# Shared FFN in fp32 with stationary weights, batch-wise routing, and eight experts left in fp32

### What does this kernel compute?

```
def _L0_xattn_ref(input, weight, bias):
    x_dq = _fp8_quant_dequant(input)
    w_dq = _fp8_quant_dequant(weight)
    return jnp.einsum('bmk,bkn->bmn', x_dq, w_dq) + bias

def _L0_ffn_ref(x, gate_w, w1, w2, w3, sw1, sw2, sw3):
    t = x.reshape(-1, DIM)
    scores = jax.nn.softmax(t @ gate_w.T, axis=-1)
    weights, indices = jax.lax.top_k(scores, TOP_K)          # 2 of 16
    for e in range(N_EXPERTS):
        w_e = jnp.sum(jnp.where(indices == e, weights, 0.0), axis=-1)
        y = y + _swiglu(t, w1[e], w3[e], w2[e]) * w_e[:, None]   # silu(t@w1.T) * (t@w3.T) @ w2.T
    return y + _swiglu(t, sw1, sw3, sw2)

x = x + _L0_xattn_ref(_layernorm(x), ctx_2048, mask)     # scales: 448 / amax of the whole array
x = x + _L0_ffn_ref(_layernorm(x), ...)
```

### What was edited?

The shared FFN leaves the scheme of tiles. Its weights stay in fp32, are loaded as one block and are the stationary operand of the upward products; the moving operand is x^T of a whole batch (256 tokens), kept in SBUF in fp32 from the turning that the gate needs as well. Twelve such products (four batches, three row blocks of 128, 128 and 96) and four downward ones are placed between attention, turning, gate and prefix counts. The gate runs in fp32 too. Routing is done batch by batch: top-2 on the logits, slots from the ranks so far, and four row writes for each batch. Ranks past the first 128 of an expert get a slot out of bounds in that pass; when all counts are known, a second pass of 14 row writes places them. The softmax weights are worked out after the last routed tile. Routed tiles 0 to 7 use their expert's fp32 weights directly and without high and low parts; those experts are split later, for the overflow tiles. The front is reordered: ScalarE normalises, VectorE does all of the context's rounding, with 16-bit terms, and the context comes in two loads.

```diff
+PLAIN = 8
+LATE_POOL = 9
...
+EXPERTS = tuple(range(PLAIN, E)) + tuple(range(PLAIN))
+HI_ORDER = tuple(2 * e + h for e in EXPERTS for h in range(2))
+LO_ON_POOL = (16, 17, 18, 19, 12, 13, 14, 15)
+LO_POOL_FIRST = 4
+LO_ON_DVE = tuple(k for k in HI_ORDER if k not in LO_ON_POOL)
+LO_AT = {-1: 1, **{s: 2 for s in range(0, 8)}, **{s: 1 for s in range(8, 15)}}
+HI_AT = {**{s: 2 for s in range(0, 8)}, **{s: 1 for s in range(8, 14)}}
...
         def split_lo(eng, k):
+            eng.wait_ge(w_hi_made, HI_ORDER.index(k) + 1)
+            if k // 2 < PLAIN:
+                eng.wait_ge(y_done, k // 2 + 1)
             lo, hi0 = main_cols(k)
             hi = slice(hi0, hi0 + lo.stop - lo.start)
             last = eng.tensor_tensor(w_lo[:, lo], lo_raw[:, lo], w_hi[:, hi].bitcast(F32), ALU.subtract)
             if k % 2 == 1:
+                st = stack_cols(k // 2)
+                last = eng.tensor_tensor(w_hi[:, st], hi_raw[:, st], stack_hi[:, stack_tmp(k), :].bitcast(F32), ALU.subtract)
             last.then_inc(w_lo_made_v if k in LO_ON_DVE else w_lo_made, 1)
...
+            def place_batch(b):
+                pool.wait_ge(slots_made, b + 1)
+                for i in (2 * b, 2 * b + 1):
+                    for k in range(TOPK):
+                        place(i, k)
+            def spill(q):
+                i, k = 1 + q // TOPK, q % TOPK
+                pool.indirect_dma_start(x_slots, bass.IndirectOffsetOnAxis(ap=spill_i[:, q:q + 1], axis=0),
+                                        r1[:, i, :], None, bounds_check=MAXT * P - 1, oob_is_err=False).then_inc(x_spilled, 16)
...
+            split_lo(g, LO_ON_POOL[0])
+            root(B)
+            split_lo(g, LO_ON_POOL[1])
+            root(B + 1)
+            split_lo(g, LO_ON_POOL[2])
...
+            place_batch(0)
+            root(B + 2)
+            place_batch(1)
+            root(B + 3)
+            place_batch(2)
+            place_batch(3)
+            pool.wait_ge(spill_made, 1)
+            for b in range(B):
+                pool.wait_ge(x_placed[b], 16 * 2 * TOPK)
+            for q in range(TOPK * (NT - 1) - 6):
+                spill(q)
+            split_lo(g, LO_ON_POOL[3])
             for j in range(MAXT):
                 scatter(j)
+                if j < 6:
+                    spill(TOPK * (NT - 1) - 6 + j)
+                if 0 <= j - LATE_POOL < len(LO_ON_POOL) - LO_POOL_FIRST:
+                    split_lo(g, LO_ON_POOL[LO_POOL_FIRST + j - LATE_POOL])
...
+            def normalise(n):
+                b = n % B
+                act.wait_ge(norm_ready, n + 1)
+                for i in (2 * b, 2 * b + 1):
+                    to = y_norm[:, i * D:(i + 1) * D] if n < B else r1[:, i, 0:D]
+                    a.activation(to, x1[:, i, :], ACT.Identity, scale=rstd[:, i:i + 1], bias=shift[:, i:i + 1]) \
+                        .then_inc(y_made if n < B else t_made, 1)
...
+            def keep_xT(i):
+                act.wait_ge(xT_in_psum, i + 1)
+                b, h = i // 2, i % 2
+                a.activation(xT_all[:, b, :, h * P:(h + 1) * P], xT_ps[i % 2][:, 0:D].rearrange("p (c s) -> p c s", c=DC),
+                             ACT.Copy).then_inc(xT_made, 1)
+            def shared_silu(n):
+                act.wait_ge(su_done, n + 1)
+                if n >= HRING:
+                    act.wait_ge(sd_done, (n - HRING) // SHK + 1)
+                m = SHC[n % SHK]
+                a.activation(h_plain[0:m, sh_slot(n), :], up_ps[n % 2][0:m, 0:S], ACT.Silu).then_inc(sh_silu, 1)
...
             def step(s):
+                if exists(s + 2):
+                    n = s + 2
+                    act.wait_ge(tile_in_psum, n + 1)
+                    if n >= 2:
+                        act.wait_ge(up_done, n - 1)
+                    to = x_plain[:, n % 2, :] if plain(n) else xT_hi[:, n % 2, :]
+                    a.activation(to, xT_ps[n % 2][:, 0:D], ACT.Copy).then_inc(xT_hi_made, 1)
                 if exists(s + 1):
                     act.wait_ge(up_done, s + 2)
                     if s >= 1:
                         act.wait_ge(h_made, s)
+                    a.activation(sil[:, (s + 1) % 2, :], up_ps[(s + 1) % 2][:, 0:INTER], ACT.Silu).then_inc(silu_made, 1)
                 if exists(s):
                     act.wait_ge(hT_in_psum, s + 1)
                     if s >= 2:
                         act.wait_ge(y_done, s - 1)
+                    to = h_plain[:, s % 2, :] if plain(s) else hT_hi[:, s % 2, :]
+                    a.activation(to, hT_ps[:, 0:D], ACT.Copy).then_inc(hT_hi_made, 1)
+                if exists(s - 1):
+                    j = s - 1
+                    act.wait_ge(y_done, j + 1)
                     if j >= YSLOT:
                         act.wait_ge(y_scattered[j % YSLOT], 16 * (j // YSLOT))
+                    a.activation(yo[:, j % YSLOT, :], y_ps[j % 2][:, 0:D], ACT.Copy).then_inc(y_copied, 1)
                 split_some(HI_AT.get(s, 0))
...
             def attend(b):
                 dve.wait_ge(mask_added[b], 16)
                 dve.wait_ge(att_done, b + 1)
                 xb = x1[:, 2 * b:2 * b + 2, :].rearrange("p h d -> p (h d)")
+                last = v.scalar_tensor_tensor(xb, att_ps[b % 2][:, :], dequant, xb, ALU.mult, ALU.add)
+                last.then_inc(attended, 1)
+                dve.wait_ge(attended, b + 1)
                 moments(B + b)
...
+            def shared_mul(n):
+                dve.wait_ge(sh_silu, n + 1)
+                m = SHC[n % SHK]
+                h = h_plain[0:m, sh_slot(n), :]
+                v.tensor_tensor(h, h, up_ps[n % 2][0:m, S:2 * S], ALU.mult).then_inc(sh_made, 1)
+            def add_z(b):
+                dve.wait_ge(sd_done, b + 1)
+                xb = x1[:, 2 * b:2 * b + 2, :].rearrange("p h d -> p (h d)")
+                v.tensor_tensor(xb, xb, z_ps[:, :], ALU.add).then_inc(z_added, 1)
...
+            def choose(b):
+                tiles = (2 * b, 2 * b + 1)
+                c = slice(2 * b, 2 * b + 2)
+                dve.wait_ge(gate_done, 2 * b + 2)
+                v.tensor_copy(logits[:, c, :], logits_ps[:, c, :]).then_inc(logits_kept, 1)
+                dve.wait_ge(logits_kept, b + 1)
+                for i in tiles:
+                    last = v.max(top[:, i, :], logits[:, i, :])
                 link(last)
+                for i in tiles:
+                    last = v.max_index(top_e[:, i, :], top[:, i, :], logits[:, i, :])
                 link(last)
+                if b == 0:
+                    dve.wait_ge(consts_made, 2)
+                link(v.tensor_tensor(picked[:, c, :, :], iota_e.unsqueeze(1).unsqueeze(1).broadcast_to([P, 2, TOPK, E]),
+                                     top_e[:, c, 0:TOPK].unsqueeze(3).broadcast_to([P, 2, TOPK, E]), ALU.is_equal))
+                v.tensor_tensor(chosen[:, c, :], picked[:, c, 0, :], picked[:, c, 1, :], ALU.add).then_inc(chosen_made, 1)
+            def slots(b):
+                dve.wait_ge(prefix_done, b + 1)
+                c = slice(2 * b, 2 * b + 2)
+                v.tensor_copy(rank[:, c, :], rank_ps[:, c, :]).then_inc(ranks_kept, 1)
+                dve.wait_ge(ranks_kept, b + 1)
+                v.tensor_scalar(away[:, c, :], rank[:, c, :], float(P), NOWHERE, ALU.is_ge, ALU.mult)
+                link(v.tensor_tensor(placed[:, c, :], rank[:, c, :], first_slot.unsqueeze(1).broadcast_to([P, 2, E]), ALU.add))
+                link(v.tensor_tensor(placed[:, c, :], placed[:, c, :], away[:, c, :], ALU.add))
+                link(v.tensor_tensor(pair_t[:, c, :, :], placed[:, c, :].unsqueeze(2).broadcast_to([P, 2, TOPK, E]),
+                                     picked[:, c, :, :], ALU.mult))
+                link(v.tensor_reduce(posf[:, c, :], pair_t[:, c, :, :], AX.X, ALU.add))
+                v.tensor_copy(r1[:, c, D + 1], posf[:, c, 0])
+                v.tensor_copy(pos_i[:, 4 * b:4 * b + 4], posf[:, c, :].rearrange("p i k -> p (i k)")).then_inc(slots_made, 1)
...
+            def spill_slots():
+                dve.wait_ge(count_done, 1)
...
+                for b in range(B):
+                    dve.wait_ge(x_placed[b], 16 * 2 * TOPK)
+                v.tensor_tensor(r1[:, rest, D + 1], posf[:, rest, 0], spillf[:, :, 0], ALU.min)
+                v.tensor_copy(spill_i, spillf.rearrange("p i k -> p (i k)")).then_inc(spill_made, 1)
...
+                if exists(s + 2):
+                    n = s + 2
+                    dve.wait_ge(slot_loaded[n % XSLOT], 16 * (n // XSLOT + 1))
+                    v.tensor_scalar(dest_of[:, n:n + 1], xg[:, n % XSLOT, D + 1:D + 2], slot_id[:, n:n + 1],
+                                    xg[:, n % XSLOT, D:D + 1], ALU.not_equal, ALU.add).then_inc(dest_made, 1)
+                    if not plain(n):
+                        dve.wait_ge(xT_hi_made, n + 1)
+                        v.tensor_tensor(xT_lo[:, n % 2, :], xT_ps[n % 2][:, 0:D], xT_hi[:, n % 2, :].bitcast(F32),
+                                        ALU.subtract).then_inc(xT_split, 1)
...
```

(301 more changed lines are left out.)

776 lines of the change are left out of this document (263 added, 513 removed).

### Where does the old version spend its time?

One profiled execution on the slowest core, in us unless ns is written; L12 is line 12 of the kernel. 1 busy time (PEld: TensorE's weight loads), 2 busy tenths in 40 slices (PEclk: granted clock), 3 DMA queues, 4 the chain that ended last, 5 costly groups with the idle time before them and its releaser, 6 DMA issues.

```text
span 189.0 us, 2980 instructions
## 1 busy us (share of the span) xinstructions
PE 122.6 (65%) x782; PEld 111.4 (59%) x782; DVE 135.1 (71%) x418; ACT 101.2 (54%) x268; POOL 105.5 (56%) x130
## 2 busy tenths in 40 slices
PE   0034420335667755999999886999999999982000
PEld 0022110114466645999998875989999999981000
DVE  2288999999971777489999999656666656640275
ACT  3037448466669911246787667675666666651000
POOL 5216899659980004787804679998645544546000
PEclk9999999999999975699999999999999999999555
DMA  5999999999960000232242222434434232000683
GB/s 167 360 394 394 404 316 315 283 257 395 397 257 3 0 0 28 90 107 96 99 114 56 61 79 60 128 99 133 130 125 138 81 87 71 2 0 2 241 300 125
DMA packets 17105, 30.20 MB, mean 160 GB/s; under 512 B 2748, under 2 KB 11327, under 8 KB 17089
## 3 DMA queue, kind: packets, MB, share of 16 engines
q1 hardware_dynamic: 13744, 24.76, 38.2%
q0 software_dynamic: 3344, 5.26, 10.3%
HBM read 20.55 MB, written 11.43 MB: 169 GB/s over the span
## 4 chain that ended last, share of the span: by engine, by line
PE 40%; DVE 32%; DMA 9%; issue 8%; ACT 7%; POOL 1%; SPq 1%; POOLq 0%; DVEq 0%; ACTq 0%
PE bank L973 19%; PE bank L982 5%; DMA r<-context_dram 4%; DMA lo_raw<-y_pairs 4%; PE bank L889 4%; ACT w_hi L439 4%; DVE r L640 3%; PE bank L994 2%; PE bank L999 2%; DVE mc_buf L648 2%; PE bank L998 2%; PE bank L996 2%; PE bank L995 2%; DVE xT_lo L666 2%; DVE r L601 2%
## 5 line engine op out<-in xcount | busy, mean ns | idle before, releaser
L408 POOL DMA_INDIRECT y_pairs<-mx_buf,smalli x31 | 30.7, 991 | 21.9 <-DVE smalli L815 16.3
L973 PE MATMUL bank<-w_hi,xT_hi 128*128 128x352 f32 (+1 forms) x94 | 35.5, 377 | 3.5 <-DVE xT_lo L666 3.5
L973 PE MATMUL bank<-w_hi,xT_lo 128*128 128x352 f32 (+1 forms) x94 | 31.8, 338 | 0.0
L973 PE MATMUL bank<-w_lo,xT_hi 128*128 128x352 f32 (+1 forms) x94 | 31.8, 338 | 0.0
L275 POOL TENSOR_TENSOR w_lo<-lo_raw,w_hi 128x608 fp32r<-128x608 f32 (+1 forms) x20 | 26.1, 1317 | 9.4 <-ACT w_hi L439 9.4
L546 ACT ACTIVATE r<-bank 128x176 f32<-128x176 f32 x47 | 14.8, 315 | 26.9 <-PE bank L973 26.9
L666 DVE TENSOR_TENSOR xT_lo<-bank,xT_hi 128x256 fp32r<-128x256 f32 x45 | 18.7, 419 | 13.6 <-ACT xT_hi L506 13.5
L401 POOL DMA_INDIRECT x_slots<-r,smalli x16 | 16.3, 1020 | 21.6 <-DVE smalli L784 17.0
L822 DVE TENSOR_TENSOR r<-r,bank 128x176 f32<-128x176 f32 x47 | 15.7, 335 | 13.0 <-ACT r L546 12.6
L889 PE MATMUL bank<-ident,r 128*128 128x128 f32 x90 | 19.7, 307 | 4.8 <-ACT r L512 4.8
L982 PE MATMUL bank<-ident,r 128*128 128x128 f32 x94 | 18.5, 279 | 6.1 <-DVE hT_lo L827 3.3
(11 more groups left out here) (130 smaller groups left out, 315.6 us busy)
## 6 DMA issues: line engine op xcount, KB each, us to landing
lo_raw<-weights_dram SPq DMA_DIRECT2D x18, 480.0 KB, 9.9
x_slots<-lo_raw SPq DMA_DIRECT2D x1, 4112.0 KB, 24.1
r<-x_slots SPq DMA_DIRECT2D x31, 128.5 KB, 2.1
hi_raw<-weights_dram SPq DMA_DIRECT2D x18, 128.0 KB, 10.5
lo_raw<-y_pairs SPq DMA_DIRECT2D x4, 512.0 KB, 5.6
x<-x_dram SPq DMA_DIRECT2D x4, 256.0 KB, 5.3
r<-context_dram SPq DMA_DIRECT2D x1, 1024.0 KB, 7.5
x<-mask_dram POOLq DMA_DIRECT2D x4, 256.0 KB, 13.9
```

What stands on the lines that cost most here:

```text
L408: pool.indirect_dma_start(y_dram, bass.IndirectOffsetOnAxis(ap=dest_of[:, j:j + 1], axis=0), yo[:, j % YSLOT, :], None, bounds_check=TOPK ...
L973: last = mm(up_ps[n % 2][:, 0:UP], a[:, x, c * P:(c + 1) * P], wt[:, bass.ds(e * row + c * UP, UP)], start=(q == 0), stop=(q == 3 * DC - 1))
```

### What were the times without the change?

| what | value |
|---|---|
| median of 3 runs | 190.31 us (189.35 to 191.14) |
| profiled execution, its own time | 190.76 us |
| span in the profile | 189.0 us |
| busy TensorE, VectorE | 122.6 us (65%), 135.1 us (71%) |
| busy ScalarE, GpSimd | 101.2 us (54%), 105.5 us (56%) |
| chain that ended last | TensorE 40%, VectorE 32%, DMA 9%, issue 8%, ScalarE 7% |
| mean granted TensorE clock | 0.934 of full |

### Did it help?

The kernel now needs 4.3% more time.

The changed kernel takes 199.24 us (197.19 to 200.33, 4 runs) against 190.38 in the same comparison: a ratio of 1.0433, 95% interval 1.0334 to 1.0532. It is slower. The profiled execution took 200.33 us; its span is 198.5 us, 9.5 more than before. It was the slowest of the four: the fastest took 3.1 us less.

The account below looks back on a forecast made before the run. It took the front as bound by VectorE, split routed tiles by TensorE and plain ones by ScalarE. First routed tile at 77 us, plus 24, 47 and 3, gave 151; 21 of tail made 172 us, range 161 to 183.

Parts of the forecast that it names:

- the start of the routed stage: Shared FFN work starts at about 36 us under the VectorE-bound front; its end and the first routed tile at 77 us.
- the head start: Before the routed stage: first routed tile at 77 us rather than 110, 33 us earlier than in the kernel before.
- The base: The kernel before, as the prediction read it: shared FFN about 72 to 109 us, first routed tile at 110 us.
- The sum: Whole kernel: first routed tile at 77 us, then 24, 47 and 3 us to 151, plus 21 us of tail, 172 us.
- The named way to slower: Shared stretch: TensorE at lower clock, shared work 62 us instead of 31, first routed tile 108, end 203 us; slower 0.04.
- The length of the routed stage: Routed tiles after 77 us: eight plain tiles 24 us, 23 split tiles 47, filling 3, ending at 151 us.
- filling: Routed stage: 3 us added to the time of the routed tiles.
- the eight fp32 tiles: First routed tiles: 3.0 us each, set by ScalarE, which splits one expert per tile, against TensorE's 2.5; 24 us in all.
- The 23 split tiles: Routed tiles after the first eight: 47 us, from almost 2.0 us a tile, bound by TensorE, in the kernel before.
- the 21 us of tail: End of the kernel: scatter, reload of the pairs, mix and store, 21 us from 168 us before, left alone by the change.
- The price of the shared products: Shared FFN on TensorE: 0.44 us per call of 256 columns, 48 calls up and 24 down, 31 us.

### Why was the prediction wrong?

The forecast was 172 us; the kernel took 199.24, 4% slower than the 190.38 before. Two things have to be explained: why it is slower than before, and why it misses the forecast.

**The main cause of the slowdown is the splitting of the first eight experts, which the change postpones into the routed stage.** ScalarE copies each routed result out of PSUM once. These copies run from 109.6 to 181.9 us (72.3 us) where they ran from 108.8 to 171.7 (62.9). Of the 9.4 us more, 7.6 lie in four steps, from tile 11 to tile 15, which take 15.6 us instead of 8; the other 1.7 lie in the fp32 tiles. In those steps VectorE and GpSimd split weights at the same time, a split on VectorE takes 1.93 us instead of 0.78, and TensorE waits 3.7 us for the last one before the first overflow tile. The last of the four steps is slow by the clock: shortly after that wait TensorE's granted clock was 0.50 from 149 to 152 us, its lower level, and with TensorE busy throughout the step took 3.0 us. With the postponed splitting left out and all else kept, the stage takes 64.4 us and the kernel 190.36, the time before the change.

The Trainium skill ("SBUF — State Buffer", section "Who interferes with whom") says that a VectorE instruction with two SBUF inputs contends with a GpSimd instruction that reads SBUF. The trace agrees: GpSimd's split ran from 141.80 to 143.30, VectorE's began at 142.04 and ended at 143.97, 0.67 us after GpSimd's. The six pieces that VectorE split from 135.9 to 147.1 us took 7.9 us, against 3.4 at the durations seen shortly before (0.78, 0.52 and 0.42). No run splits there on one engine alone, so how much of the 7.6 us the collision costs, and how much the work itself, is not shown.

**The step that failed in the forecast is the start of the routed stage.** I let the shared work start at 36 us, under a front bound by VectorE's work, and put its end, and the first routed tile, at 77 us, 41 us later. It did start at 34.5, but the first tile's first product starts at 103.8, 26.8 us late. That is nearly the whole miss, since the length that I forecast for the rest came out right, if by luck. From 30 to 104 us VectorE worked only 35.9 of 74 us: the stretch is a chain of short waits through engines that each keep their order. Two delays in it were shown.

- GpSimd's 0.7 us root for the second layernorm stands behind four row writes of an earlier batch, twice. VectorE waited 13.2 us. With only these roots moved ahead the first copy came 13.0 us earlier and the kernel took 189.75 us, 9.5 less. Some 3 of the 13.0 us were there before either wait, so about 10 belong to the order.
- The shared products stand in TensorE's order between gate, ranks and turning. I had priced them at 31 us; they held TensorE for 43.7, much of it at a lower clock (0.84 of full on average from 30 to 104 us). With most of their work left out, and the order kept, the first copy came 12.6 us earlier and the kernel took 187.04 us.
- With both (and one more swap, of the last batch's slots, whose own effect stays open) the first copy came 24.3 us earlier, the first routed product started at 77.6 us, and the kernel took 175.23 us. Order and products ate the head start in about equal parts. Only the order can be won back without leaving work out, and that alone brought the kernel level with the one before; no run joins it with leaving out the late splitting.

**The base was misread as well.** I took the first routed tile before to start at 110 us, from the pieces that the chain happened to show. Its first product starts at 101.5 us, 7.4 ahead of its copy; from here to the end follow the products of exactly 31 tiles:

```profile
101.48 0.41 PE L973 MATMUL bank<-w_hi,xT_hi 128*128 128x352 f32 x1
```

The sum did not use that start, but the head start that it promised over the kernel before was 33 us where 77 us would have given 24.5.

**The named way to slower came near in its number, with a mechanism that was right only in part.** It had the shared work at 62 us, the first tile at 108 and the end at 203, by TensorE at its lower clock. Lower clocks were there: 8 records of an upward product took 3.4 us around 78 us, in a stretch granted 0.70 on average, and 1.98 at 97 us, granted 1.00. But the shared products took 43.7 us and not 62, and about 10 us of the delay were GpSimd's order.

**The length of the routed stage came out right by luck.** I forecast 74 us from the first routed tile to the point 21 us ahead of the end; from 103.8 to 177.5 it was 73.7. Three errors cancel. For filling and the eight fp32 tiles I had 27 us, with ScalarE's splitting setting 3.0 us a tile; up to the copy of tile 7 they took 25.5, at 2.83 us a tile, and still take 2.83 when the splitting in them is left out and ScalarE idles, so TensorE sets them. The 23 split tiles I priced at 2.0 each, 47 us; from the copy of tile 7 to that of tile 30 they took 52.6, because of the splitting above. And the 21 us of tail begin 4.4 us ahead of the last copy, which the sum counted twice. The tail itself was 16.6 us from the last copy against 17.3, nearly unchanged as assumed.

**The price of the shared products was right for the higher clock only.** At the rate seen around 95 us they would take 12 x 1.9 + 4 x 2.8 = 34 us, near the 31 forecast. The 43.7 us that they took are 12.7 more than the forecast.

### What carries over to other kernels?

When work is moved forward into a stretch that looks idle, ask what stands ahead of each short, critical instruction in its engine's queue: here a root of 0.7 us behind four row writes kept VectorE waiting 6.7 us once and 6.5 us a second time. When preparation is postponed, find the first consumer that waits for all of it, and see which engines will do it at the same time. A stage's start is read from an instruction that only this stage issues, not from the pieces that the critical chain happens to show.

### What did the runs show of the hardware?

The granted clock did not always tell the rate. This piece of the changed kernel's chain (start, us, what) lies in a stretch whose granted clock reads 1.00:

```profile
34.62 3.61 PE bank L847 x8
```

Eight records of the same kind took 3.38 us at 76.9 us, granted 0.70 between 75 and 80, and 1.89 us at 95.0, granted 1.00. TensorE had been busy only 9.5 of the 20 us from 20 to 40. The next such product shows it in one and the same place of two runs, first in the changed kernel, then with the late splitting left out, both granted 1.00 from 35 to 45 us:

```profile
40.15 3.23 PE L847 MATMUL bank<-r,sw 128*128 128x256 f32 x8
```
```profile
38.52 1.89 PE L847 MATMUL bank<-r,sw 128*128 128x256 f32 x8
```

What slowed the one at 40.15 us is not shown.

A plain fp32 tile holds TensorE for 2.83 us where one split into three fp32r products holds it for 2.0: here fp32 without splitting spared the other engines work, not TensorE.
